# A gated cross-attention and FP8 FFN kernel: its prologue put in another order, with VectorE's share of the early LayerNorms moved to ScalarE

### What does this kernel compute?

```
def reference(x, ctx, igate_w, igate_b, fgate_w, fgate_b, out_w, kernel, s_in, s_k, bias):
    # x, ctx: (128, 256, 512) f32; 8 heads of 64
    x = x + xattn(layernorm(x), ctx, ctx)
    x = x + ffn(layernorm(x))

def xattn(q, k, v):                       # per batch and head
    gi = concat([q, k, v], -1)
    ig, fg = gi @ igate_w.T + igate_b, gi @ fgate_w.T + fgate_b
    cs = cumsum(log_sigmoid(fg))
    log_D = where(tril, cs[:, None] - cs[None, :], -inf) + ig[None, :]
    m = max(log_D, -1)
    C = (q @ k.T / sqrt(64)) * exp(log_D - m)
    h = (C / (maximum(abs(C.sum(-1)), exp(-m)) + 1e-6)) @ v
    return layernorm_per_head(h) * out_w

def ffn(z):                               # z as bfloat16
    y = fp8_e4m3fn(z / s_in) @ fp8_e4m3fn(kernel / s_k) * (s_in * s_k)
    return bfloat16(y) + bias
```

### What does the change do?

- SyncE's first loads are put in another order: x of the first four batches and their keys earlier, w_ffn, the output weight and the bias in pieces of their own; the blanks of the two groups are stored one by one, the first as soon as one copy of the own rows is made; the parts of the first group are stored and the first two batches' parts loaded between the loads of x, keys and context.
- The prologue takes batches 0 to 3, scans the first group, and only then takes batches 4 and 5. ScalarE applies both halves of their LayerNorms; VectorE applies none.
- VectorE no longer does the fourth quarter of the FFN weights. It prepares all four (two in the prologue, two in slots -1 and 0), GpSimd rounds all four; the scratch for them is part of x1 and g_sb, and the heads of batch 1 wait for the last. The bias rows move from slot -4 to slot 1.
- The copies of the own rows go from VectorE to GpSimd; the remainder and the low part of the first group's parts from GpSimd to VectorE.
- TensorE's filling matmuls (keep_clock) are changed: 4096 and 3072 columns in slot -3 fall away, those of the prologue are cut and moved.
- The branch tests `narrow` (the opposite condition), so that the path that is not taken now stands second. With the scales of these inputs (1.0) both kernels take slots with wide_z False.

store_parts and load_parts are now helpers called by SyncE, scan_rest and parts_low helpers called by VectorE (first group) or GpSimd. The diff, cut:

```diff
--- before.py
+++ after.py
@@ -290,10 +289,10 @@
                 slot(Batch(index), *mode)
 
         def slots_by_range(eng, slot):
-            with eng.If(eng.value_load(wide[0:1, 0:1].bitcast(i32)) > 0):
+            with eng.If(eng.value_load(narrow[0:1, 0:1].bitcast(i32)) > 0):
+                slots(slot, False)
+            with eng.Else():
                 slots(slot, True)
-            with eng.Else():
-                slots(slot, False)
 
         def live(b):
             return b.exists(B)
@@ -376,14 +375,18 @@
...
 
-            return (x1[:, (c + 1) % 2, i, :] for i in range(2))
-
-
-        N_FFN_W_SET, N_WHOLE_SET = ROUNDING * (C - 1), SPLITTING + ROUNDING
-        N_POOL_SET, N_FIRST_SET, N_SCAN_SET = 2, 11, 12
+            if c % 2 == 0:
+                return (x1[:, 1, i, :] for i in range(2))
+            tiles = g_sb[:, 1, :, :, :].rearrange("p t c w -> p t (c w)")
...
+
+
+        N_FFN_W_SET = ROUNDING * C
+        N_POOL_SET = 2
+        N_NORM_SET, N_GATE_SET, N_SCAN_SET, N_IDENT_SET = 3, 6, 7, 8
         N_BIAS = 7
         N_WIDE = (SPLITTING + ROUNDING) * WIDE_PIECES
-        N_PARTS, N_BLANK, N_PART_SET = 16 * 4, 16 * 2, 3 + PART_RING
+        N_PARTS, N_PART_SET = 16 * 4, 3
...
@@ -403,6 +408,42 @@
...
+        def scan_rest(queue, eng, b):
+            queue.wait_ge(*high_set.of(b))
+            if b.follows(GROUP):
+                queue.wait_ge(*parts_set.of(b - GROUP))
+            eng.tensor_tensor(rest[:, :], am[:, b.k // GROUP % 2, :], parts[:, 0, :], ALU.subtract).then_inc(rest_set.sem, 1)
+
+        def parts_low(queue, eng, b):
+            queue.wait_ge(*middle_set.of(b))
+            eng.tensor_tensor(parts[:, 2, :], rest[:, :], parts[:, 1, :], ALU.subtract).then_inc(parts_set.sem, 1)
+
+        def store_parts(queue, b):
+            g = b.k // GROUP % 2
...
@@ -492,53 +507,58 @@
...
             sp.dma_start(w_gates[:, :, :, :], gate_w).then_inc(gate_w_in, 16)
-            for col, s in ((0, s_in), (1, s_k)):
-                sp.dma_start(sc[:, col:col + 1], s.partition_broadcast(P)).then_inc(scales_in, 16)
+            sp.dma_start(own_rows[Q:ROWS, :], c_own).then_inc(own_rows_in, 16)
             begin_x(Batch(1))
+            begin_x(Batch(2))
             begin_keys(Batch(0))
-            begin_x(Batch(2))
+            begin_x(Batch(3))
             begin_keys(Batch(1))
             sp.dma_start(b_if[:, :], gate_b).then_inc(scan_consts_in, 16)
             sp.dma_start(gsel[:, :, :], c_gsel).then_inc(scan_consts_in, 16)
-            sp.dma_start(own_rows[Q:ROWS, :], c_own).then_inc(scan_consts_in, 16)
-            begin_x(Batch(3))
             begin_keys(Batch(2))
             begin_keys(Batch(3))
+            for col, scale in ((0, s_in), (1, s_k)):
+                sp.dma_start(sc[:, col:col + 1], scale.partition_broadcast(P)).then_inc(scales_in, 16)
+            sp.dma_start(w_ffn[:, :, :], ffn_w.rearrange("(c p) f -> p c f", p=P)).then_inc(ffn_w_in, 16)
             begin_x(Batch(4))
+            blank(0)
             begin_x(Batch(5))
+            load_c(ZERO)
+            begin_x(Batch(6))
             begin_keys(Batch(4))
-            sp.dma_start(w_ffn[:, :, :], ffn_w.rearrange("(c p) f -> p c f", p=P)).then_inc(weights_in, 16)
-            sp.dma_start(b_ffn[:, :], bias.partition_broadcast(P)).then_inc(weights_in, 16)
-            sp.dma_start(w_out[:, :], out_w.partition_broadcast(P)).then_inc(weights_in, 16)
+            store_parts(sp, ZERO)
             begin_keys(Batch(5))
-            for index in range(EARLY, EARLY + 3):
-                begin_x(Batch(index))
-            load_c(ZERO)
-            blank()
             sp.wait_ge(first_zeroed, 1)
             load_first(ZERO)
-            begin_x(Batch(EARLY + 3))
-            store_parts(ZERO)
-            for index in range(PART_RING):
-                load_parts(Batch(index))
-            for index in range(EARLY, RING):
-                begin_keys(Batch(index))
+            load_parts(sp, ZERO)
+            begin_x(Batch(7))
+            begin_keys(Batch(6))
+            begin_x(Batch(8))
+            blank(1)
+            load_c(Batch(1))
+            begin_keys(Batch(7))
+            sp.dma_start(w_out[:, :], out_w.partition_broadcast(P)).then_inc(weights_in, 16)
+            load_parts(sp, Batch(1))
+            load_first(Batch(1))
+            load_c(Batch(2))
+            sp.dma_start(b_ffn[:, :], bias.partition_broadcast(P)).then_inc(weights_in, 16)
+            begin_x(Batch(9))
 
             def slot(m):
                 if live(m + 10):
                     load_x(m + 10)
                 if live(m + 1 - PART_RING) and live(m + 1):
-                    load_parts(m + 1)
+                    load_parts(sp, m + 1)
                 if live(m - 1):
                     load_own(m - 1)
                 if live(m + 7):
                     load_keys(m + 7)
-                if live(m) and live(m + 1):
+                if live(m) and live(m + 1) and m.k > 0:
...
@@ -796,26 +813,32 @@
                     states(m + 3)
 
 
-            for index in range(EARLY):
+            for index in range(GROUP):
                 for i in range(2):
                     turn_round(Batch(index), i)
-                if index >= 1:
-                    gates(Batch(index - 1))
-                if index == GROUP:
-                    scan_rows(ZERO)
-            gates(Batch(EARLY - 1))
-            pe.wait_ge(*gates_kept.of(Batch(EARLY - 2)))
+                if index >= 2:
+                    gates(Batch(index - 2))
+            gates(Batch(GROUP - 2))
+            gates(Batch(GROUP - 1))
+            scan_rows(ZERO)
+            pe.wait_ge(dve_set, N_IDENT_SET)
             keep_clock(3072, turn_ps)
+            for i in range(2):
+                turn_round(Batch(GROUP), i)
+            keep_clock(2048, turn_ps)
             scan_turn(ZERO)
-            keep_clock(4096, turn_ps)
+            for i in range(2):
+                turn_round(Batch(GROUP + 1), i)
+            keep_clock(2048, turn_ps)
+            gates(Batch(GROUP))
+            gates(Batch(GROUP + 1))
             slots_by_range(pe, slot)
 
         @block.scalar
         def _(act):
             af = nc.scalar.activation
             nc.scalar.preload_act_table_set("natural_log_exp_and_others")
-            act.wait_ge(dve_set, N_FIRST_SET)
-            act.wait_ge(pool_set, N_POOL_SET)
+            act.wait_ge(dve_set, N_NORM_SET)
 
             def keep_turned(b, i):
                 act.wait_ge(*turned[i].of(b))
@@ -860,8 +885,7 @@
...
-                    for sem_and_count in queries_normed(b - 2):
-                        act.wait_ge(*sem_and_count)
+                    act.wait_ge(*q_normed.of(b - 2))
...
@@ -1044,29 +1068,44 @@
...
 
-            for index in range(EARLY + 2):
-                if index < EARLY:
+            for index in range(GROUP + 1):
+                if index < GROUP:
                     x_logs(Batch(index))
                     x_rstds(Batch(index))
-                if 1 <= index <= EARLY:
-                    norm_apply(Batch(index - 1), 0)
-                if index == GROUP + 2:
-                    keep_gates(Batch(index - 3))
-                for i in range(2):
-                    if index >= 2:
+                if index >= 1:
+                    for t in range(T):
+                        norm_apply(Batch(index - 1), t)
+                if index >= 2:
+                    for i in range(2):
                         keep_turned(Batch(index - 2), i)
-                if index >= 3 and index != GROUP + 2:
-                    keep_gates(Batch(index - 3))
-                if index == GROUP + 2:
-                    scan_abs(ZERO)
-                    scan_exp(ZERO)
-                    scan_relu(ZERO)
-                    scan_log(ZERO)
+                if index == GROUP:
+                    keep_gates(Batch(0))
+            for i in range(2):
+                keep_turned(Batch(GROUP - 1), i)
+            for index in range(1, GROUP):
+                keep_gates(Batch(index))
+            scan_abs(ZERO)
+            scan_exp(ZERO)
+            scan_relu(ZERO)
+            scan_log(ZERO)
+            x_logs(Batch(GROUP))
+            x_rstds(Batch(GROUP))
             parts_high(ZERO)
             parts_middle(ZERO)
             scan_exps(ZERO)
-            keep_gates(Batch(EARLY - 1))
+            for t in range(T):
+                norm_apply(Batch(GROUP), t)
+            x_logs(Batch(GROUP + 1))
+            x_rstds(Batch(GROUP + 1))
+            for i in range(2):
+                keep_turned(Batch(GROUP), i)
+            for t in range(T):
+                norm_apply(Batch(GROUP + 1), t)
             keep_facs(ZERO)
+            for i in range(2):
+                keep_turned(Batch(GROUP + 1), i)
+            keep_gates(Batch(GROUP))
+            keep_gates(Batch(GROUP + 1))
             slots(slot)
 
         @block.vector
@@ -1080,29 +1119,32 @@
...
-            dve.wait_ge(pool_set, N_POOL_SET)
```

(172 more changed lines are left out.)

67 lines of the change are left out of this document (18 added, 49 removed).

### What did one profiled run look like?

The page is one execution under the profiler, slowest core; times in us unless marked ns, Lnnn a source line. Parts: engine busy times, 40 slices in busy tenths (PEclk is TensorE's granted clock), DMA queues, the critical chain, the costliest instruction groups (busy, mean ns, idle before and its releaser), DMA issues.

```text
span 279.5 us, 10159 instructions; the slowest of 8 cores (273.3 to 279.5 us)
## 1 busy us (share of the span) xinstructions
PE 214.3 (77%) x3963; PEld 141.7 (51%) x3978; DVE 225.4 (81%) x554; ACT 164.8 (59%) x394; POOL 181.1 (65%) x164
## 2 busy tenths in 40 slices
PE   0069660086598789999979899987999999987385
PEld 0055420042476566667656666755666766654131
DVE  1988613999928789999898989879898999999943
ACT  1068830244077678968887795866656647645150
POOL 8360040299094698687688769759879797779700
PEclk9999997559689999999999999999999999999959
DMA  5998894696216747988858669657466536323013
GB/s 130 296 338 212 254 329 127 168 311 192 72 46 182 206 116 225 287 232 247 261 202 257 188 206 245 202 187 196 141 193 215 175 118 198 108 94 123 2 75 150
DMA packets 19179, 52.48 MB, mean 188 GB/s; under 512 B 3832, under 2 KB 6008, under 8 KB 19128
## 3 DMA queue, kind: packets, MB, share of 16 engines
q1 hardware_dynamic: 19128, 51.79, 60.5%
HBM read 41.72 MB, written 10.06 MB: 185 GB/s over the span
## 4 chain that ended last, share of the span: by engine, by line
PE 45%; DVE 27%; issue 14%; ACT 8%; DMA 4%; POOL 1%; DVEq 1%; SPq 0%; ACTq 0%; POOLq 0%
PE work L685 10%; PE y L734 7%; PE qk L651 5%; DVE bn L1160 4%; PE turn L572 3%; ACT zq L983 2%; PE work L664 2%; PE y L732 2%; DMA x_sb<-in_x 2%; PE work L698 2%; PE y L712 2%; PE turn L585 2%; DVE dec L1194 2%; PE arg L631 2%; DVE o_sb L1295 2%
## 5 line engine op out<-in xcount | busy, mean ns | idle before, releaser
L398 POOL TENSOR_TENSOR x<-x,w_out 128x512 f32<-128x512 f32 x30 | 43.0, 1434 | 2.1
L393 POOL TENSOR_TENSOR x<-x,h_r 128x512 f32<-128x512 f32 x30 | 32.4, 1080 | 18.3 <-DVE x L1245 14.5
L685 PEld LDWEIGHTS work<-c_first,dec 128*64 128x64 f32 x512 | 32.4, 137 | 11.8 <-issue 11.7
L685 PE MATMUL work<-c_first,dec 128*64 128x65 f32 x512 | 36.5, 224 | 2.3 <-DVE carry L1201 1.4
L651 PE MATMUL qk<-qT,kT 64*64 64x128 f32 (+1 forms) x1024 | 29.4, 253 | 10.2 <-DVE dec L1194 10.2
L685 PE MATMUL work<-c_sb,dec 128*64 128x65 f32 x512 | 36.8, 224 | 0.5 <-issue 0.5
L403 POOL TENSOR_TENSOR x<-x,o_sb 128x512 f32<-128x512 f32 x29 | 36.8, 1288 | 0.0
L651 PEld LDWEIGHTS qk<-qT,kT 64*64 64x64 f32 x1024 | 25.1, 136 | 16.3 <-issue 13.3
L837 ACT ACTIVATE dec<-arg 128x384 f32<-128x384 f32 x64 | 30.5, 477 | 4.8 <-PE arg L634 4.8
L685 PEld LDWEIGHTS work<-c_sb,dec 128*64 128x64 f32 x512 | 32.4, 138 | 0.6 <-issue 0.6
L1160 DVE BATCH_NORM_STATS2 bn<-x_sb 128x6 f32<-128x512 f32 x32 | 21.4, 685 | 11.9 <-issue 10.5
(11 more groups left out here) (169 smaller groups left out, 555.4 us busy)
## 6 DMA issues: line engine op xcount, KB each, us to landing
c_sb<-in_ctx SPq DMA_DIRECT2D x16, 520.0 KB, 7.3
x_sb<-in_x SPq DMA_DIRECT2D x16, 512.0 KB, 6.8
kT<-in_keys SPq DMA_DIRECT2D x16, 512.0 KB, 7.8
o_sb<-in_x SPq DMA_DIRECT2D x16, 512.0 KB, 5.4
out<-o_sb SPq DMA_DIRECT2D x15, 512.0 KB, 3.5
c_first<-in_ctx SPq DMA_DIRECT2D x32, 130.0 KB, 5.4
arg_queries<-query_parts SPq DMA_DIRECT2D x16, 144.0 KB
query_parts<-arg_queries SPq DMA_DIRECT2D x2, 576.0 KB
```

Source lines behind the costliest of these rows:

```text
L393: eng.tensor_tensor(h, h, h_r[:, t * NH:(t + 1) * NH].unsqueeze(2).broadcast_to([P, NH, DH]), ALU.mult).then_inc(h_normed[t].sem, 1)
L398: eng.tensor_tensor(h, h, w_out[:, :], ALU.mult).then_inc(h_scaled[t].sem, 1)
L685: last = mm(work_ps[rows, u, c * W:(c + 1) * W], heads_dec[:, slot * Q:(slot + 1) * Q], src, start=True, stop=True)
```

### What were the times without the change?

| | us |
|---|---|
| median of 3 runs | 282.25 (280.97 to 283.48) |
| profiled execution, its own time | 281.26 |
| span of its slowest core | 279.5 |
| spans of the 8 cores | 273.3 to 279.5 |

### Did it help?

The kernel now needs 1.9% more time.

The kernel after takes 286.5 us (median of 5 runs, 286.2 to 289.5) against 282.4 us of the kernel before on the same chip: ratio 1.0191, 95% interval 1.0136 to 1.0247. The profiled execution took 289.53 us, the slowest of the five; its slowest core has a span of 287.8 us. The forecast was 271.

The account below looks back on a forecast made before the run. TensorE was taken to bound the running pipeline, so its earlier start counts: the first product 13 to 21 us sooner, less 5 us given back, a gain of 11 us to 271 us, between 262 and 280.

Parts of the forecast that it names:

- TensorE bounds the running pipeline: From 80 to 240 us TensorE is busy 148.74 of 160 us, VectorE 142.08; only how early this begins counts.
- The scan of the first group 5 us earlier: In the prologue, the scan moves before batches 4 and 5: 5 us earlier than 29.93, bounded by ScalarE.
- the first product of scores and decays (batch 0) at 51 to 59 us: VectorE's first product, before at 72.10: near 59 if the entry stall stays, near 51 without; 13 to 21 us earlier.
- the stall of 10.03 us at VectorE's entry to the slots: VectorE stands after 36.50 entering the slots; if it stays, VectorE enters at about 38 and leaves at 48.
- VectorE's early path is rid of the fourth quarter and the bias: The FFN weights' quarter and the bias leave VectorE's work before the first product, worth another 8 to 10 us.
- 5 us of the lead given back: Taken off the 13 to 21 us for GpSimd's four quarters and loads needed sooner, leaving a gain of 11 us.
- loads must come sooner: Loads of x, keys and context must come sooner against busy queues; part of the 5 us taken off.
- GpSimd's four quarters hold the heads of batch 1 till about 68 us: GpSimd rounds four quarters at some 8 us each, 32 us from about 34, so batch 1's heads wait.
- The way to a slower kernel (287 us, half clock and GpSimd): TensorE at half clock longer, GpSimd holding the first heads beyond 90: about 287 us; slower by over 1% had chance 0.09.
- the columns missing in the first slot: TensorE's columns that kept it busy in the first slot; without them it may stay at the half clock longer.

### Why was the prediction wrong?

The kernel got 1.9% slower (286.5 us against 282.4) where 271 us was forecast, because the early start was real (the first product of scores and decays came 15.7 us sooner) and all of it was lost within two batches, and then some more. The largest loss: VectorE stands for late loads of x between the two products of batch 0, ahead of the product that TensorE needs. With the statistics that need this x put behind the product, and nothing else changed, the kernel after is level with the kernel before.

- **That TensorE bounds the running pipeline, which the change does not touch, so that all that counts is how early it begins.** Right as a reading of before; wrong in taking the slots behind as untouched. From the first product of batch 3 to that of batch 10 the kernel after takes 89.6 us against 84.8 (means of the cores). TensorE stops in the middle of groups of matmuls that wait for nothing, 4.1 us a core, none before; the core without such a stop took 85.6 us, the one with 8.0 us of them 93.7. The order of the branch's arms, which the change turned round, has a share in them: with the old order put back they fell to 1.1 us, with the new order put into the kernel before they appeared there, 3.6 us. It is not the whole cause: with the old order, the loads in another order and the bias rows earlier, 3.1 us a core were left, most of them between 79 and 88 us.
- **The scan of the first group 5 us earlier, the first product of scores and decays (batch 0) at 51 to 59 us.** Right in the main: the scan started at 25.78 instead of 29.93, and the product at 54.5 instead of 70.2 (mean of the cores), a lead of 15.7 us. Of the stall of 10.03 us at VectorE's entry to the slots, 0.4 were left; the forecast had left open whether it would stay, and it went with the order of the branch's arms (with the old order put back, 5.4 to 7.2 us). The 51 was a slip: 59 less the stall of 10 is 49.
- **That VectorE's early path is rid of the fourth quarter and the bias, worth 8 to 10 us.** The fourth quarter of the FFN weights left it. The bias rows did not: they were made one batch later, in slot 1, ahead of the second product of batch 1, and that made the step from the first product of batch 1 to that of batch 2 long: 20.0 us instead of 13.8. Their own 3.7 us stand on VectorE while TensorE idles 3.5 us; TensorE then runs its weighted sums in 2.00 us instead of 1.08, at a granted clock of 0.5. With the bias rows put ahead of the products with the carried state, where VectorE had stood for TensorE anyway, the step took 13.9 us and the kernel 1.5% less (intervals just overlapping), and 2.0% less (intervals apart) once seven loads were issued earlier too.
- **5 us of the lead given back.** This is the term that failed: 15.7 us of lead and 5.8 more were given back (spans 282.7 against 276.9, means of the cores), 9.3 between the first products of batches 0 and 1, 6.2 between those of batches 1 and 2, the rest behind. The main cause of the slower time is the first part of it: between the two products of batch 0, VectorE, in its order, takes the LayerNorm statistics of batches 9 and 10, and stands 6.3 to 10.1 us on every core for their x; in the kernel before it has no such wait. With nothing changed but those statistics put behind the product, that product came at 58.5 us instead of 67.4, and the kernel went from 1.9% slower than before to level with it (ratio 0.9975, 0.9933 to 1.0016).
- **That loads must come sooner was said, but no wait was priced.** SyncE issues everything in one order. It stood 15.4 us for the first group's parts (the scan's result, which it stores); the DMA share fell to 0.23 from 28 to 36 us, where before it was 0.88, and the loads of keys, x and context behind it were issued together from 36.6 to 43 us. With seven loads issued ahead of that store the share was 0.99, the wait for x fell by some 3 of 8 us and the kernel took 284.8 us (1.1% slower than before). Behind it SyncE stands again, for the second blank and the parts (8.1 us for the blank in the kernel after; 5.5 and 5.7 us with the seven loads ahead). That the rest of the lateness lies there is likely but not shown: no run took these waits away.
- **That GpSimd's four quarters hold the heads of batch 1 till about 68 us.** Wrong: the last quarter is rounded only at 75.4 us, and even so holds nothing, as VectorE takes the heads of batch 1 at 94.5 (core 0).
- **The way to a slower kernel (287 us, half clock and GpSimd).** Near in its number, and that is luck: GpSimd did not hold the first heads. TensorE was at the half clock for longer, from 50 to 250 us 22.2 us a core against 16.0 before, from 80 us on 11.1 against 0.4 (records of the granted clock, mean of the cores); on core 0 the clock falls at 65.5 and 82.6 us, while TensorE stands for VectorE. The forecast had blamed the columns missing in the first slot; no run put those back, so what they would bring is open.

Together, seven loads ahead and the bias rows earlier made it 1.0% faster than before (0.9903, 0.9857 to 0.9949), with the first product of batch 3 7.2 us ahead. What all the edits together would give, the statistics behind the product with them, was not run.

### What carries over to other kernels?

When an early stage is shortened, read for each engine what stands next in its order and when its inputs land; the lead is worth only what the first late input leaves of it, on any engine that works in order and that another waits for. Put work whose input may be late (statistics of later batches, constants, a store that depends on a scan) behind the operation that another engine waits for, and in a loader's order put loads that depend on nothing ahead of a store that depends on computation. A gain of 10 us at one instruction's start says nothing of the end: take the same landmark in each batch and see where the lead falls.

### What did the runs show of the hardware that was not expected?

- The order of the two arms of a branch decides whether VectorE stalls behind it. With the slots that run in the second arm VectorE stood 5.4 to 10.0 us at its entry (kernel before, and kernel after with the old condition) and 3.1 to 7.0 us (old condition, loads and bias rows moved too); with them in the first arm 0.43 us on all cores of the kernel after, and under 1.3 us on seven of eight in the kernel before (3.2 on the eighth). The Trainium skill, page "Runtime: NRT & Kernel Launch", section "Instruction fetch mechanics", says that a taken branch to code outside the current window has to wait for a fetch by DMA. The entry stall agrees with it: on core 0 of the kernel before, transfers on the instruction queues start at 43.4, 44.7 and 46.5 us, within the stall from 36.50 to 46.53; in the kernel after none starts between 34.7 and 52.7 us.
- TensorE's stops in the middle of a group, 0.8 to 4.7 us each over all runs, stand beside no wait. In the kernel after a 16 KB transfer on an instruction queue starts beside each of the 20 stops on the eight cores, from 1.9 us before it to 0.1 us behind its begin (on core 0 at 124.4 and 131.6 us, stops at 125.16 and 131.63). Such transfers start some 6 us apart (median), and most have no stop beside them. That the stops are late instruction blocks is read from this coincidence; why the order of the arms brings them on in straight code is open. The same section of the Trainium skill says that such block crossings are mostly hidden; here they were hidden in the kernel before (no such stop) and not in the kernel after (up to 8.0 us on a core).
- A wait can cost TensorE twice: after 6.97 and 3.49 us idle (core 0 of the kernel after), the next 32 matmuls of the weighted sum took 2.00 us instead of 0.94 to 1.08, at a granted clock of 0.5 instead of 1.0, that is 1.2 instead of 2.4 GHz.
